# Token tiles of 128 in place of batches of 112 for the residual, the norms and the projections back to it

**Trace summary.** One profiled execution on the slowest core, in us unless ns is written; L12 is line 12 of the kernel. 1 busy time (PEld: TensorE's weight loads), 2 busy tenths in 40 slices (PEclk: granted clock), 3 DMA queues, 4 the chain that ended last, 5 costly groups with the idle time before them and its releaser, 6 DMA issues.

```text
span 1593.0 us, 37772 instructions
## 1 busy us (share of the span) xinstructions
PE 1528.7 (96%) x13974; PEld 1335.7 (84%) x13974; DVE 937.3 (59%) x2522; ACT 1023.8 (64%) x2944; POOL 825.0 (52%) x1380
## 2 busy tenths in 40 slices
PE   7999999999999999999999999999999988799998
PEld 6888878888889898888888889888888877678778
DVE  7566554545567555654455556654545568767773
ACT  6566666667652555776666672566667678678881
POOL 3665347676552544546666654256676733433321
PEclk9999999999999999999999999999999999999999
DMA  5233110001110100210010120111000111011000
GB/s 166 79 103 97 61 47 18 19 18 45 42 53 31 52 24 5 71 54 19 20 34 18 42 71 30 54 44 35 19 18 28 38 55 41 23 33 33 19 1 24
DMA packets 40501, 67.13 MB, mean 42 GB/s; under 512 B 8064, under 2 KB 15008, under 8 KB 40320
## 3 DMA queue, kind: packets, MB, share of 16 engines
q1 hardware_dynamic: 39888, 64.68, 12.7%
q10 hardware_dynamic: 432, 0.04, 0.0%
HBM read 59.16 MB, written 5.54 MB: 41 GB/s over the span
## 4 chain that ended last, share of the span: by engine, by line
PE 83%; DVE 7%; ACT 4%; issue 3%; POOL 1%; DMA 1%; SPq 1%; DVEq 0%; ACTq 0%
PE pG L1245 48%; PE pO L1245 12%; PE pG L1440 12%; PE pS L1245 9%; ACT P L1621 1%; DVE KF L1769 1%; DMA V<-ctxT 1%; DVE nmax L1766 1%; DVE W L1699 1%; DVE nmax L1751 1%; SPq L1201 1%; DVE bn L1681 0%; PE pG L1496 0%; DVE full L1829 0%; DVE x L1809 0%
## 5 line engine op out<-in xcount | busy, mean ns | idle before, releaser
L1890 POOL TENSOR_SCALAR P<-P,rinv 112x375 f32<-112x375 f32 (+1 forms) x640 | 322.8, 517 | 239.7 <-DVE rinv L1775 238.9
L1621 ACT ACTIVATE P<-pS,nmax 112x375 f32<-112x375 f32 (+1 forms) x640 | 307.9, 497 | 108.4 <-DVE nmax L1751 108.3
L1245 PE MATMUL pG<-hT_hi,W 128*128 128x224 f32 (+1 forms) x1312 | 299.7, 308 | 9.5 <-DVE hT_lo L1836 3.6
L1634 ACT ACTIVATE PT<-pG 125x336 f32<-125x336 f32 (+1 forms) x448 | 198.2, 469 | 86.3 <-PE pG L1440 86.0
L1245 PEld LDWEIGHTS pG<-hT_hi,W 128*128 128x128 f32 x1312 | 224.5, 193 | 21.9 <-DVE W L1699 3.8
L1440 PE MATMUL pG<-ident,P 112*125 112x112 f32 (+1 forms) x1472 | 226.0, 278 | 11.8 <-POOL P L1890 6.4
L1751 DVE TENSOR_REDUCE nmax<-pS 112x1 f32<-112x375 f32 (+1 forms) x448 | 228.0, 549 | 6.5 <-PE pS L1245 5.3
L1440 PEld LDWEIGHTS pG<-ident,P 112*125 112x125 f32 (+1 forms) x1472 | 186.0, 176 | 43.5 <-issue 8.6
L1245 PE MATMUL pG<-src,W 128*128 128x376 f32 (+1 forms) x956 | 221.5, 355 | 0.4 <-ACT whole_f L1569 0.2
L1245 PE MATMUL pG<-hT_lo,W 128*128 128x224 f32 (+1 forms) x656 | 195.6, 298 | 0.0
L1245 PEld LDWEIGHTS pG<-src,W 128*128 128x128 f32 (+1 forms) x956 | 159.6, 190 | 27.7 <-issue 25.2
(11 more groups left out here) (139 smaller groups left out, 2966.5 us busy)
## 6 DMA issues: line engine op xcount, KB each, us to landing
wraw<-wts SPq DMA_DIRECT2D x110, 256.0 KB, 2.5
src<-ctx_split SPq DMA_DIRECT2D x64, 282.0 KB, 3.0
ctx_split<-hid_lo_t SPq DMA_DIRECT2D x8, 564.0 KB, 3.6
whole_f<-wts SPq DMA_DIRECT2D x14, 256.0 KB, 6.3
V<-ctxT SPq DMA_DIRECT2D x8, 376.0 KB, 4.2
src_half<-ctx_split SPq DMA_DIRECT2D x21, 94.0 KB, 3.2
bo_b<-bo SPq DMA_DIRECT2D x10, 112.0 KB, 2.9
out<-x SPq DMA_DIRECT2D x8, 112.0 KB, 1.9
```

The source lines that it names most:

```text
L1245: return nc.tensor.matmul(o, l, r, start=first, stop=last)
L1621: ins = act.activation(o, pS[U % 4][0:T, i * n:(i + 1) * n], ACT.Exp, bias=nmax[:, r, i:i + 1], accum_out=rsum[:, r, i:i + 1])
L1634: act.activation(o[0:sh.krows, 0:n], g[0:sh.krows, 0:n], ACT.Copy).then_inc(pt_ready, 1)
L1890: ins = pool.tensor_scalar(o, o, rinv[:, r, i:i + 1], st.nscale, ALU.mult, ALU.mult)
```

**Old kernel.**

- time, median of 3 runs (range): 1591.92 us (1591.04 to 1593.62)
- the profiled execution, its time: 1594.82 us
- its span: 1593.0 us
- TensorE (PE) busy: 1528.7 us (96%)
- ScalarE (ACT) busy: 1023.8 us (64%)
- VectorE (DVE) busy: 937.3 us (59%)
- GpSimd (POOL) busy: 825.0 us (52%)
- PE busy from 0 to 40 us: 30.07 us
- PE busy from 1300 to 1500 us (small heads): 176.12 of 200 us
- mean granted clock of TensorE: 0.989 of full speed
- share of PE in the chain that ended last: 83%

**Computes.**

```python
def _ln(x, g, b):
    m = jnp.mean(x, axis=-1, keepdims=True)
    v = jnp.var(x, axis=-1, keepdims=True)
    return (x - m) * jax.lax.rsqrt(v + EPS) * g + b

def _attn(xq, xc, Wq, Wk, Wv, Wo, bo):          # blocks 0 and 1: 16 heads of 64
    q = (xq @ Wq).reshape(B, N, HEADS, D_HEAD)
    k = (xc @ Wk).reshape(B, S, HEADS, D_HEAD)
    v = (xc @ Wv).reshape(B, S, HEADS, D_HEAD)
    attn = jax.nn.softmax(jnp.einsum('bnhd,bshd->bhns', q, k) * scale, axis=-1)
    out = jnp.einsum('bhns,bshd->bnhd', attn, v).reshape(B, N, HEADS * D_HEAD)
    return out @ Wo + bo

# x: (8, 112, 256), context: (8, 375, 192), float32
# block 0 (block 1 the same with the tanh gelu)
x = _attn(_ln(x, g1, b1), _ln(x, g1, b1), Wq1, Wk1, Wv1, Wo1, bo1) + x
x = _attn(_ln(x, g2, b2), context, Wq2, Wk2, Wv2, Wo2, bo2) + x
x = _geglu_ff(_ln(x, g3, b3), Wp, bp, Wf, bf) + x      # 256 -> 2*1024 -> 256
# block 2
x = x + cross_attention(_ln(x), context)                # 16 heads of 64
# block 3: masked self- and cross-attention, 16 heads of 16, gelu MLP 256 -> 1024 -> 256
x = x + masked_self_attention(_ln(x)) ; x = x + masked_cross_attention(_ln(x), enc)
x = x + gelu(_ln(x) @ mlp1_w + mlp1_b) @ mlp2_w + mlp2_b
```

**Patch.** The 896 tokens are taken as one row of 7 tiles of 128 instead of 8 batches of 112. The residual, its load and store, the layer norms, the output projections and the second feed-forward matrix go by these tiles. Attention itself stays by batch. A batch ends inside a tile, so the heads are written into a ring of two tiles (256 columns) and a batch's heads are written in two parts where they run over the end of the ring. The output projection of a tile waits for the last batch that has a token in it. The first feed-forward product is cut into 512 and 384 tokens instead of 448 and 448. Loads and stores of `x` are cut where a batch or a tile ends. The places of the pieces in `fill` and `tail` are moved to fit. The core of the diff:

```diff
...
 CHUNK = 4 * T
+TOK = 128
+NTILE = B * T // TOK
+HC = 4 * TOK
...
+def tiles_of(b, n=1):
+
+    return range(b * T // TOK, ((b + n) * T - 1) // TOK + 1)
+
+
+def last_batch(j):
+
+    return ((j + 1) * TOK - 1) // T
+
+
+def half_tiles(c):
+
+    return range(4 * c, min(4 * c + 4, NTILE))
+
+
+def half_tokens(c):
+
+    return len(half_tiles(c)) * TOK
+
+
+def segments():
+
+    out, n = [], 0
+    while n < B * T:
+        m = min((n // T + 1) * T, (n // TOK + 1) * TOK, B * T)
+        out.append((n // TOK, n % TOK, n // T, n % T, m - n))
+        n = m
+    return out
+
+
+def ring_columns(s, b):
+
+    a = (s * B + b) * T % (2 * TOK)
+    if a + T <= 2 * TOK:
+        return [(a, 0, T)]
+    n = 2 * TOK - a
+    return [(a, 0, n), (0, n, T - n)]
+
+
+def ring_user(s, b):
+
+    n = ((s * B + b) * T + T - 1) // TOK - 2
+    return Ev("wo", n // NTILE, n % NTILE) if n >= 0 else None
 
...
-        if i == 1 and b:
-            out.append(Ev("wo", s, b - 1))
-        if i == 0 and b >= 2:
-            out.append(Ev("lnt", st.ln + 1, b - 2))
+        if i == 1 and b > 1:
+            out.append(Ev("wo", s, b - 2))
+        if i == 0 and b > 2:
+            out.append(Ev("lnt", st.ln + 1, b - 3))
...
         if i == 2:
-            if b:
-                out.append(Ev("wo", s, b - 1))
-            elif opened:
-                out.append(Ev("wo", s - 1, B - 1))
+            if b > 1:
+                out.append(Ev("wo", s, b - 2))
+            elif opened and not b:
+                out.append(Ev("wo", s - 1, NTILE - 1))
...
-            needs += [turned_norm(STAGES[s].ln, 2 * b + j) for j in range(2)]
+            needs += [turned_norm(STAGES[s].ln, j) for j in tiles_of(2 * b, 2)]
...
-            needs += [("dve", Ev("tb", s, b))] if STAGES[s].small else [("dve", Ev("ao", s, b, o)) for o in range(2)]
+            needs += [("dve", Ev("tb", s, last_batch(b)))] if STAGES[s].small else [("dve", Ev("ao", s, last_batch(b), o)) for o in range(2)]
...
-        x = sb("x", [T, B, C])
+        x = sb("x", [TOK, NTILE, C])
...
+        AOT_hi, AOT_lo = sb("AOT_hi", [128, 8, 2 * TOK], F32R), sb("AOT_lo", [128, 8, 2 * TOK], F32R)
...
+        def wo_columns(e):
+
+            a = (e.s * NTILE + e.b) % 2 * TOK
+            return slice(a, a + TOK)
+
+        def ring_free(eng, s, b):
+
+            f = ring_user(s, b)
+            if f is not None:
+                wait(eng, pieces, piece_no[f])
+
+        def load_x(eng, tiles, done):
+
+            for j, p, f, t, n in segments():
+                if j in tiles:
+                    eng.dma_start(x[p:p + n, j, :], x_in[t:t + n, f, :]).then_inc(done, 16)
+
+        def x_count(tiles):
+            return 16 * sum(j in tiles for j, p, f, t, n in segments())
...
-                    sp.dma_start(x[:, part, :], x_in[:, part, :]).then_inc(x_in_sem[s], 16)
-                    if s == 1:
+                    if s == 0:
+                        load_x(sp, range(1), x_in_sem[0])
+                    else:
+                        load_x(sp, range(2, NTILE), x_in_sem[2])
                         for i in range(2):
-                            sp.dma_start(bo_b[:, i, :], bo[i:i + 1, :].broadcast_to([T, C])).then_inc(bo_in, 16)
...
-            sp.wait_ge(out_done, 16 * B)
+                    for j, p, f, t, n in segments():
+                        if j == b:
+                            sp.dma_start(out[t:t + n, f, :], x[p:p + n, j, :]).then_inc(out_done, 16)
+            sp.wait_ge(out_done, x_count(range(NTILE)))
 
...
                 elif e.kind == "wo":
+                    f, ring_cols = last_batch(b), wo_columns(e)
                     if st.small:
-                        wait(pe, ao_split, mask_no(s, b) + 1)
+                        wait(pe, ao_split, mask_no(s, f) + 1)
                     else:
-                        wait(pe, ao_lo, ao_no[Ev("ao", s, b, 1)])
+                        wait(pe, ao_lo, ao_no[Ev("ao", s, f, 1)])
                     slot, col, ks = st.o
                     passes = []
                     for n in range(2 if st.small else sh.NT):
-                        t, step = (ao_tiles(e)[n], WQ) if st.small else (n, C)
+                        step = WQ if st.small else C
                         hi, lo = w_view(slot, 0, col + n * step, C), w_view(slot, 1, col + n * step, C)
-                        passes += [(AOT_hi[:, t, :], hi), (AOT_hi[:, t, :], lo), (AOT_lo[:, t, :], hi)]
-                    accumulate(g[0:T, 0:C], passes).then_inc(pieces, 1)
+                        passes += [(AOT_hi[:, n, ring_cols], hi), (AOT_hi[:, n, ring_cols], lo), (AOT_lo[:, n, ring_cols], hi)]
+                    accumulate(g[:, 0:C], passes).then_inc(pieces, 1)
                 elif e.kind == "ta":
...
-                        ins = nc.tensor.transpose(g[:, k * T:(k + 1) * T], hn[:, n % 2, k * 128:(k + 1) * 128], ident[0:T, 0:T])
+                        ins = nc.tensor.transpose(g[:, k * TOK:(k + 1) * TOK], hn[:, n % 2, k * 128:(k + 1) * 128], ident[:, :])
...
-                    for j in range(4):
-                        wait(pe, hT_ready, hT_no[Ev("lnt", ff.ln, 4 * b + j)])
+                    for j in half_tiles(b):
+                        wait(pe, hT_ready, hT_no[Ev("lnt", ff.ln, j)])
+                    tok = slice(b * HC, b * HC + half_tokens(b))
...
-                    tok = slice(b % 4 * T, (b % 4 + 1) * T)
+                    tok = slice(b % 4 * TOK, (b % 4 + 1) * TOK)
                     h_hi, h_lo, _ = hidden_tiles(s, b // 4)
                     passes = []
                     for t in range(8):
                         hi, lo = w_view(ff.out, 0, t * C, C), w_view(ff.out, 1, t * C, C)
                         passes += [(h_hi[:, t, tok], hi), (h_hi[:, t, tok], lo), (h_lo[:, t, tok], hi)]
-                    accumulate(g[0:T, 0:C], passes).then_inc(pieces, 1)
+                    accumulate(g[:, 0:C], passes).then_inc(pieces, 1)
 
...
+            load_x(act, range(1, 2), x_in_sem[1])
...
-                    n = wos.index(Ev("wo", s, b))
-                    if n:
-                        wait(act, pieces, piece_no[wos[n - 1]])
-                    ins = act.activation(AOT_hi[:, 4 * e.i:4 * e.i + 4, :],
-                                         pO[:, 0:4 * T].rearrange("p (t n) -> p t n", t=4), ACT.Copy)
+                    ring_free(act, s, b)
+                    for a, c, n in ring_columns(s, b):
+                        ins = act.activation(AOT_hi[:, 4 * e.i:4 * e.i + 4, a:a + n],
+                                             pO[:, 0:4 * T].rearrange("p (t n) -> p t n", t=4)[:, :, c:c + n], ACT.Copy)
                     ins.then_inc(ao_hi, 1)
                 elif e.kind == "tb":
                     wait(act, bias_in, 384)
 
...
-                        dve.tensor_tensor(AOT_lo[:, 4 * e.i:4 * e.i + 4, :], pO[:, 0:4 * T].rearrange("p (t n) -> p t n", t=4),
-                                          AOT_hi[:, 4 * e.i:4 * e.i + 4, :].bitcast(F32), ALU.subtract).then_inc(ao_lo, 1)
+                        for a, c, n in ring_columns(s, b):
+                            ins = dve.tensor_tensor(AOT_lo[:, 4 * e.i:4 * e.i + 4, a:a + n],
+                                                    pO[:, 0:4 * T].rearrange("p (t n) -> p t n", t=4)[:, :, c:c + n],
+                                                    AOT_hi[:, 4 * e.i:4 * e.i + 4, a:a + n].bitcast(F32), ALU.subtract)
+                        ins.then_inc(ao_lo, 1)
...
```

More of the change, by code:

```diff
@@ L237, in fill @@
     if st.self_ and not st.small:
-        if s == 0 and b < 3:
+        if s == 0 and 2 + 2 * b + i < NTILE:
             out.append(Ev("lnt", 0, 2 + 2 * b + i))
-        if s == 2 and b < 2:
+        if s == 2 and 4 + 2 * b + i < NTILE:
             out.append(Ev("ff2", 1, 4 + 2 * b + i))
@@ L248, in fill @@
             out.append(Ev("v", s, b + 1, i))
-        if s == 2 and 1 <= 2 * b + i <= 4:
+        if s == 2 and 1 <= 2 * b + i <= NTILE - 4:
             out.append(Ev("lnt", 3, 3 + 2 * b + i))
@@ L274, in fill @@
         if b == 2:
[L275 to L278, removed]
+            out.insert(1, Ev("wo", 4, NTILE - 1))
+        if b == 3:
+            out.append(Ev("lnt", st.ln, NTILE - 1))
+        if b > 3:
+            out.insert(1, Ev("wo", s, b - 4))
+        if b > 4:
+            out.append(Ev("lnt", st.ln + 1, b - 5))
         return out
@@ L291, in fill @@
         if i == 0 and b == 0 and opened:
-            out.append(Ev("lnt", st.ln, B - 2))
-        if b == 0 and s == 4:
+            out.append(Ev("lnt", st.ln, NTILE - 2))
+        if b == 0 and s == 4 and 4 + i < NTILE:
             out.append(Ev("ff2", 3, 4 + i))
@@ L302, in fill @@
         if i == 2:
-            if b:
-                out.append(Ev("wo", s, b - 1))
-            elif opened:
-                out.append(Ev("wo", s - 1, B - 1))
+            if b > 1:
+                out.append(Ev("wo", s, b - 2))
+            elif opened and not b:
+                out.append(Ev("wo", s - 1, NTILE - 1))
         if i == 3:
```

(53 more changed lines are left out.)

123 lines of the change are left out of this document (60 added, 63 removed).

**Effect.** The edit saved 1.7% of the run time.

The kernel after takes 1565.8 us (median of 4 runs, 1564.13 to 1568.49) beside 1592.77 us for the kernel before in the same series. The ratio is 0.9833, 95% interval [0.9816, 0.985], which is 26.6 us off (0.0167 x 1593), give or take 2.7. The forecast was 1570 us, range 1560 to 1583.

What follows compares the result with a forecast made beforehand. TensorE, busy 96% of the span, was taken to bound the kernel: 1592 us less about 27 gross gain plus 5 given back makes 1570 us, range 1560 to 1583 with 8 chances in 10.

Steps and rivals of the forecast that it cites:

- The gain, 24.7 us from 204 matmuls at 0.121 us: Output projections and second feed-forward products on TensorE: seven tiles instead of eight batches drop 204 of 1,632 matmuls, saving 24.7 us.
- Ten norm turns, 2 us: Ten of 80 norm turns go, at 0.27 us each, some 2 us after the rest grow by 16 columns.
- A wider loaded operand, 2 us in the likely case and up to 10: Loading 128 columns instead of 112 costs a few ns on each of 1,428 matmuls: 2 us likely, up to 10.
- The comparison with 224 streamed columns: With 128-wide operands, 224 columns cost 0.113 us a matmul, hardly less than 256 beside 112, so width may cost.
- Split evictions, 2 us: Heads over the ring's end take two evictions each on ScalarE and VectorE; mostly covered, 2 us lost.
- The start, 1 us: At the kernel's start, cut loads of x delay the first weights, costing 1 us.
- The small heads hide little of the gain: In the small-head stages, TensorE idles 24 of 200 us, yet these stages hide little of the gain.
- The strongest way to the other side: Cross-attention value products held up by about 35 splits (17 us), wider operands 10, start 5: 1597 us; slower given 0.04.

**Why the prediction was right.**

The forecast was 1592 us less 27 for matmuls and norm turns that go, plus 5 for what the change costs, which is 1570 us. The main cause of the outcome is the number of streamed matmuls on TensorE, which is busy 96% of the time. A matmul of 256 streamed columns costs nearly the same whether it yields 112 or 128 tokens (a median of 0.118 and 0.120 us from start to start). Seven tiles instead of eight batches issue 1428 in place of 1632, and with the 204 issued again, and all else of the change left in, the kernel took 1592.7 us, 0.9998 times the kernel before [0.9989, 1.0007].

- *The gain, 24.7 us from 204 matmuls at 0.121 us.* Right. Putting 204 back cost 26.3 us, give or take 3.1, and putting 408 back 47.9, give or take 3.8, so 0.117 to 0.129 us each (0.118 to 0.122 when the times are brought to the same granted clock, an estimate). TensorE's busy time fell by 24.3 us.
- *Ten norm turns, 2 us.* Somewhat too high. Doing all 70 turns twice cost 8.4 us, give or take 3.7, which is 0.12 us a turn, because a good part of the 0.27 us from a turn to the next work doesn't grow with a second turn (0.36 us for two in a row). Ten are then worth about 1.2 us by that price; ten done twice showed no difference.
- *A wider loaded operand, 2 us in the likely case and up to 10.* Right in size for the kernel after, but not for the reason given. There a projection of 24 takes 2.96 us, against 2.90 before, which is an estimate of 3 us over 1428 matmuls. The width alone doesn't do that in the projections: the kernel before with operands 128 wide in 1536 of its matmuls took 1.1 us more, give or take 1.4, and its projection 2.90 us. What makes the 0.06 us wasn't found. The comparison with 224 streamed columns (0.113 us, as dear as 256) misled: at 224 the load of a 128-wide operand seems to set the pace.
- *Split evictions, 2 us.* Right in size, loosely. From no splits to 112 splits the time rose by 5.4 us, give or take 3.9, which is 2 us for the 42 of the change; taking the 42 away gave 4.1 us, give or take 3.8. TensorE's waits for the heads went from 4.8 to 4.3 us with the change itself, and are 3.5 us without splits.
- *The start, 1 us.* The first product begins 0.46 us later. With x loaded in a row by one queue it began 0.83 us later still and the time stayed the same, so the term is at most small.
- *The small heads hide little of the gain.* Right. Their stages took 262.3 us in place of 264.8, at least the 1.7 us that their 12 matmuls and two norm turns are worth.

The forecast was 4.2 us too high, 1570 for 1565.8 us. Over half of that isn't in its terms: TensorE's mean granted clock was 0.9908 in the runs of the kernel after and 0.9884 in 54 runs of the kernel before, where 0.001 of clock goes with 1.0 to 1.3 us. That makes 2 to 3 us, an estimate, for which the forecast had no term. The 24 to 25 us that are left stand beside the 22 us that it expected on balance. The measured prices (24.7 for the count, 1.2 for the turns, less 2 for the splits and about 3 for the dearer matmuls) add up to 21 us, and their intervals, 3 to 4 us each, hold the rest. That the sum came so near is thus in part luck, while its main term was shown.

The strongest way to the other side, 17 us for value products held up by about 35 split evictions, 10 for width and 5 for the start, was wrong in all three. The change makes 42 splits, and 112 of them cost 5.4 us; the wider operand cost 1.1 us (give or take 1.4) by itself and the dearer matmuls about 3 in the kernel after, and the start nothing that shows.

Placing the projections later, with more room for the heads, was tried alone in the kernel before and gained nothing: 3.3 us slower, give or take 1.8, of which about 1 us goes with a lower clock.

**What to carry to other kernels.**

When TensorE bounds the kernel and one operand is loaded with fewer than 128 columns against a fixed stream, count how many loads a full width saves: here an eighth of 1632 matmuls was 26 us of 1593. The wider operand by itself cost 1.1 us, give or take 1.4, beside 256 streamed columns. Uneven batch borders can be paid with a ring and split copies on other engines, here at about 0.05 us each. Price a small operation by doing all of its kind twice, since the distance to the next start also holds gaps. And read the granted clock of every run before explaining a few us: here 2 to 3 of 26.6 us went with it.

**What the runs showed of the hardware that was not expected.**

Executions of the same kernel differ in their mean granted clock. Over 54 runs of the kernel before it lies between 0.986 and 0.995, and 0.001 of it goes with 1.0 to 1.3 us of the 1593.

After the 5.2 us in which TensorE stood still, its granted clock was 0.50 of full speed, the lower level of 1.2 GHz. Two stretches of the kernel after (us; busy time and count of PE, PEld, DVE, ACT, POOL; clock, DMA share, GB/s):

```profile
1290.00:1300.00 10.00, 9.77 (x147) 8.97 (x144) 8.33 (x19) 9.70 (x33) 2.28 (x5) 1.00 0.04 13
...
1342.00:1345.00 3.00, 3.00 (x64) 2.57 (x60) 1.24 (x2) 0.87 (x4) 0.81 (x2) 0.50 0.02 5
```

The 32 score matmuls behind the wait took 1.85 us, against 1.05 us for the same set at full clock some 35 us earlier. So here a wait of 5 us costs about 0.8 us more in the next set alone; the same set took 1.85 us behind the waits of 5.0 and 5.2 us in the two runs with the order changed.

The last 13.4 us before the final addition are matmuls without a wait, in the chain of waits of the kernel after:

```profile
1549.92 13.43 PE pG L1316 x107
```

Before, that stretch was 15.4 us with 126 matmuls.
